# Routing results kept in a PSUM bank, two norms' roots in one chain, four score banks for the first pairs, and a new issue order

## The edit

- The router's tiles move in part from SBUF to bank 3 (`route`), so that most of its two-operand operations have one operand or the result in PSUM. Its steps go from 21 to 20 (a multiply is folded into the last one). They stand between the scaling of one group of attention and the product with the values of the next, since bank 3 is shared, and wait for that scaling.
- The roots of norm A of pair q and of norm S of pair q - 3 are one GpSimd chain on tiles twice as wide, at norm S's place.
- For the units before `DOUBLE` (46) the scores alternate between banks 0/1 and 6/7. A unit's scores then wait for the exponentials of the unit two before, not of the last one. In this stretch the experts' second product also alternates between banks 6 and 0. The first 24 units have their own places (`head_...`), with the scores four steps earlier.
- In several functions the order of the waits changes, and most places in `AT` move by a few steps.

```diff
+        gate_p, ties_p, equal_p, picked_p = (route(64 * k, TILES, NE) for k in range(4))
+        gmax_p, open_p = (route(256 + 16 * k, TILES, NG) for k in range(2))
...
+        ROOT_AS = root_buffers("as", 2 * TILES)
+        LN_A = ln_buffers("a", xn_a, a_h, ROOT_AS, 0)
+        LN_S = ln_buffers("n", xn_s, n_h, ROOT_AS, 1, S_LATE)
...
+        def as_root_gpsimd(pool, q):
+            if q >= S_LATE:
+                pool.wait_ge(LN_S["s_mv"], q - S_LATE + 1)
+            if q > S_LATE:
+                pool.wait_ge(LN_S["s_xn"], q - S_LATE)
+            if q < PAIRS:
+                pool.wait_ge(LN_A["s_mv"], q + 1)
+            if q:
+                pool.wait_ge(LN_A["s_xn"], min(q, PAIRS))
+            root_gpsimd(pool, ROOT_AS, q)
...
+        DOUBLE = (SCAN + AT["s_decay_scalar"] - 8) // 16 * 2
+        def score_bank(n):
+            return bank[6 + n % 2] if n < 2 * DOUBLE and n // 2 % 2 else bank[n % 2]
+        def exp_before_scores(m):
+            return 2 * m if m >= DOUBLE else 2 * (m - 1)
...
         def up_bank(n):
-            return bank[0] if n < FREE else bank[1]
+            if n >= FREE:
+                return bank[1]
+            m = (EXPERT + AT["m_up_tensor"] + EVERY * n) // 8
+            return bank[6] if m < DOUBLE and m % 2 == 0 else bank[0]
...
-            a_scale_vector=45, a_stats_vector=-89, a_end_vector=149, b_stats_vector=152,
-            m_route_vector=[167, 167, 167, 167, 169, 169, 169, 169, 170, 170, 170, 171, 172, 172,
-            173, 173, 174, 174, 174, 178, 178], m_end_vector=327, s_stats_vector=328,
+            a_scale_vector=45, a_stats_vector=-71, a_end_vector=149, b_stats_vector=152,
+            m_route_vector=[173, 173, 175, 176, 176, 178, 179, 179, 180, 181, 181, 181, 181, 181,
+            183, 183, 183, 183, 183, 183], m_end_vector=328, s_stats_vector=329,
...
+            head_scores_tensor=-4, head_max_vector=[-2, 1], head_exp_scalar=[3, 5],
+            head_turn_tensor=[6, 9], head_turn_scalar=[7, 12], s_read_gpsimd=4, m_weigh_gpsimd=8,
...
             if k == 0:
                 dve.wait_ge(m_exp, p + 1)
+                if groups_scaled(st):
+                    dve.wait_ge(a_on, groups_scaled(st))
...
-                nc.vector.tensor_tensor(ties[:, :, :, :].rearrange(flat_g), ties[:, :, :, :].rearrange(flat_g),
-                                        tie[:, :].unsqueeze(1).broadcast_to([P, TILES, NG * NG]), ALU.mult).then_inc(m_ch, 1)
+                nc.vector.tensor_tensor(ties_p, ties_p, tie[:, :].unsqueeze(1).broadcast_to([P, TILES, NG * NG]),
+                                        ALU.mult).then_inc(m_ch, 1)
...
             if p >= FREE_PAIR and (p, m) != (FREE_PAIR, 0):
+                act.wait_ge(s_h, at - 1)
                 act.wait_ge(s_z1, 1)
-                act.wait_ge(s_h, at - 1)
             elif at:
                 act.wait_ge(s_h, at)
+            act.wait_ge(s_in[n % RING], landed(p, n))
```

More of the change, by code:

```diff
@@ L1 @@
 import itertools
+import math
 from contextlib import ExitStack
@@ L170, in build, with route @@
         gz_t = [step[:, 2, :], step[:, 1, :]]
+        def route(lo, *shape):
+            ap = bank[3][:, lo:lo + math.prod(shape)]
+            if len(shape) == 1:
+                return ap
+            if len(shape) == 2:
+                return ap.rearrange("p (a b) -> p a b", b=shape[1])
+            return ap.rearrange("p (a b c) -> p a b c", b=shape[1], c=shape[2])
         gate = sb("gate", [P, TILES, NE])
@@ L175, in build, with ln_buffers, root_buffers @@
         picked = sb("picked", [P, TILES, NE])
-        equal = sb("equal", [P, TILES, NE])
         prefix = sb("prefix", [P, TILES, NE])
-        top8 = sb("top8", [P, TILES, 8])
-        few = sb("few", [P, TILES])
         gmax = sb("gmax", [P, TILES, NG])
         beats = sb("beats", [P, TILES, NG, NG])
-        ties = sb("ties", [P, TILES, NG, NG])
-        grank = sb("grank", [P, TILES, NG])
-        we = sb("we", [P, TILES, WROWS])
[L186 to L189, removed]
+        gate_p, ties_p, equal_p, picked_p = (route(64 * k, TILES, NE) for k in range(4))
+        ties = route(64, TILES, NG, NG)
+        gmax_p, open_p = (route(256 + 16 * k, TILES, NG) for k in range(2))
+        top8 = route(288, TILES, 8)
+        few = route(320, TILES)
+        we = sb("we", [P, TILES, WROWS])
+        def ln_buffers(name, xn, s_done, root=None, half=0, late=0):
+            r = root or root_buffers(name, TILES)
+            part = slice(half * TILES, (half + 1) * TILES)
+            return dict(st=sb("st_" + name, [P, TILES, 6]), root=r, late=late, mv=r["mv"][:, part, :], rstd=r["rstd"][:, part],
+                        nw=r["nw"][:, part], s_rstd=r["s_rstd"], xn=xn, s_st=sem(name + "_st"), s_mv=sem(name + "_mv"),
                         s_xn=sem(name + "_xn"), s_tr=sem(name + "_tr"), s_h=s_done)
+        def root_buffers(name, n):
+            return dict(mv=sb("mv_" + name, [P, n, 2]), sd=sb("sd_" + name, [P, n]), rstd=sb("rstd_" + name, [P, n]),
+                        nw=sb("nw_" + name, [P, n]), s_nw=sem(name + "_nw"), s_rstd=sem(name + "_rstd"))
         a_h, b_h, n_h, f_h = sem("a_h"), sem("b_h"), sem("n_h"), sem("f_h")
-        LN_A = ln_buffers("a", xn_a, a_h)
+        S_LATE = 3
+        ROOT_AS = root_buffers("as", 2 * TILES)
+        LN_A = ln_buffers("a", xn_a, a_h, ROOT_AS, 0)
         LN_B = ln_buffers("b", xn_b, b_h)
-        LN_S = ln_buffers("n", xn_s, n_h)
+        LN_S = ln_buffers("n", xn_s, n_h, ROOT_AS, 1, S_LATE)
         LN_F = ln_buffers("f", xn_s, f_h)
@@ L268, in build @@
         LAST_PAIR, FREE_PAIR = PAIRS - 1, PAIRS - 2
-        ROUTE_STEPS, EXPERT, EVERY = 21, 192, 8
+        ROUTE_STEPS, EXPERT, EVERY = 20, 192, 8
         SCAN = 388
@@ L300, in build @@
-            s_read_gpsimd=4, m_weigh_gpsimd=8, s_input_gpsimd=-3, a_root_gpsimd=-81,
-            b_root_gpsimd=154, s_root_gpsimd=328, f_root_gpsimd=521, s_step_vector=[368, 372],
+            a_out_tensor=[78, 144], a_out_scalar=[79, 146], s_end_vector=[448, 503],
+            a_spread_sync=[[-20, -45, -11, 5], [24, 30, 52, 73]], a_scatter_sync=[[-18, 9], [30,
+            74]], x_a_sync=-109, x_res_sync=101, a_store_sync=-37, m_store_sync=185,
+            m_fetch_sync=-7, s_rows_sync=376, s_rows_in_sync=[379, 392, 384, 388],
@@ new lines, in build @@
+            s_store_sync=[372, 375], s_fetch_sync=-13, f_store_sync=538, m_gate_tensor=1,
+            m_up_tensor=5, m_down_tensor=11, a_turn_tensor=[6, 10], a_values_tensor=39,
+            a_inverse_tensor=41, s_sum_tensor=6, a_turned_tensor=-46, a_keys_tensor=-40,
+            a_values_in_tensor=-35, a_query_tensor=-32, f_end_tensor=530, a_back_tensor=148,
+            b_turned_tensor=158, m_logits_tensor=164, m_weights_tensor=185, m_back_tensor=327,
+            s_turned_tensor=341, s_in_x_tensor=[348, 357], s_step_tensor=[363, 367],
@@ new lines, in build @@
+            s_rows_tensor=371, s_in_z_tensor=[390, 395], f_out_tensor=507, f_back_tensor=511,
+            f_turned_tensor=526, f_mix_tensor=527, s_decay_scalar=-1, m_tanh_scalar=3,
+            a_turn_scalar=[9, 12], a_exp_scalar=[3, 4], a_values_scalar=40, a_norm_scalar=-50,
+            a_turned_scalar=-42, a_keys_scalar=-38, a_values_in_scalar=-34, a_query_scalar=-29,
+            b_norm_scalar=158, b_turned_scalar=161, m_logits_scalar=164, m_weights_scalar=186,
+            m_end_scalar=325, s_norm_scalar=337, s_turned_scalar=344, s_conv_scalar=[350, 360],
@@ new lines, in build @@
+            s_conv_vector=[[348, 348, 351, 351], [359, 360, 360, 360]], s_silu_vector=[357, 364],
+            s_zgate_vector=[393, 398], f_res_vector=511, f_stats_vector=512, f_end_vector=532,
+            head_scores_tensor=-4, head_max_vector=[-2, 1], head_exp_scalar=[3, 5],
+            head_turn_tensor=[6, 9], head_turn_scalar=[7, 12], s_read_gpsimd=4, m_weigh_gpsimd=8,
+            s_input_gpsimd=-3, b_root_gpsimd=155, s_root_gpsimd=328, f_root_gpsimd=522,
+            s_step_vector=[369, 372],
@@ L319, in build @@
-                s_silu_vector=[314, 325], s_step_vector=[333, 340], s_zgate_vector=[405, 419],
-                s_end_vector=[418, 480], f_res_vector=506, f_stats_vector=512, s_root_gpsimd=285,
-                f_root_gpsimd=500,
+                m_store_sync=187, s_rows_sync=333, s_rows_in_sync=[348, 356, 356, 358],
+                s_store_sync=[332, 341], f_store_sync=527, a_back_tensor=150, m_weights_tensor=187,
+                m_back_tensor=278, s_turned_tensor=290, s_in_x_tensor=[300, 315],
@@ new lines, in build @@
+                s_step_tensor=[329, 331], s_rows_tensor=332, s_in_z_tensor=[396, 412],
+                f_out_tensor=494, f_back_tensor=506, f_turned_tensor=523, f_mix_tensor=524,
+                f_end_tensor=527, b_norm_scalar=159, b_turned_scalar=159, m_weights_scalar=190,
+                m_end_scalar=283, s_norm_scalar=293, s_turned_scalar=299, s_conv_scalar=[318, 324],
+                s_step_scalar=[332, 332], s_rows_scalar=336, s_z_scalar=[402, 414],
```

(121 more changed lines are left out.)

90 lines of the change are left out of this document (20 added, 70 removed).

## What the kernel has to compute

```python
h = layernorm(x) * (1 + ca) + sa                 # norm A
x = x + ga * attention(h)                        # 16 heads of 8, 4 key groups, relative positions, softmax over 256 keys
h = layernorm(x) * (1 + cb) + sb                 # norm B
s = sigmoid(h @ Wg.T)                            # router, 16 experts in 4 groups
# best 2 groups by their best expert, best 4 experts in those, weights s / sum * 2.5
x = x + gb * sum_e w_e * (W2[e] @ (silu(W1[e] @ h + b1) * (W3[e] @ h + b3)) + b2)
h = layernorm(x) * (1 + ca2) + sa2               # norm S
x = x + ga2 * mamba(h)                           # conv, 256 channels x 16 states, scan over 256 tokens
h = layernorm(x) * (1 + cb2) + sb2               # norm F
x = x + gb2 * tanh(h @ W @ A1 @ A2 + b)
```

## Where the time went without the edit

| what | value |
|---|---|
| device time, median of 3 | 2718.4 us (2712.68 to 2719.95) |
| the profiled execution | 2723.16 us, its span 2721.4 us |
| PE busy | 2139.4 us (79%) |
| VectorE (DVE) busy | 1956.9 us (72%) |
| GpSimd (POOL) busy | 1724.0 us (63%) |
| ScalarE (ACT) busy | 1624.3 us (60%) |
| chain that ended last | PE 30%, DVE 22%, POOL 16%, issue 14%, DMA 7%, ACT 7%, SPq 4% |

### Profiler output for the unedited kernel

How to read it: one execution, slowest core, us unless ns; L and a number is a source line. 1 busy time by engine, 2 the same in 40 slices (tenths; PEclk the granted TensorE clock), 3 DMA queues, 4 the chain that set the end, 5 groups by cost and what they waited for, 6 DMA issues and landing times.

```text
span 2721.4 us, 41804 instructions
## 1 busy us (share of the span) xinstructions
PE 2139.4 (79%) x11705; PEld 1002.0 (37%) x11840; DVE 1956.9 (72%) x3193; ACT 1624.3 (60%) x4159; POOL 1724.0 (63%) x2236
## 2 busy tenths in 40 slices
PE   4778988879798887878788887978888797877543
PEld 3344433434344333434343433434334343332110
DVE  2444658787786868777686868778587877778776
ACT  2655656666575666666566665757666566644442
POOL 1012258586776858577685857678585867777643
PEclk9889999999899999989899998989999899999665
DMA  7535395766667586665768676666857667454442
GB/s 141 90 61 102 58 177 109 148 129 143 122 112 156 104 158 127 147 125 117 136 120 166 121 133 126 127 130 124 164 109 146 127 140 129 97 127 128 118 117 69
DMA packets 534880, 338.84 MB, mean 125 GB/s; under 512 B 353929, under 2 KB 453177, under 8 KB 534201
## 3 DMA queue, kind: packets, MB, share of 16 engines
q1 hardware_dynamic: 534652, 336.16, 62.3%
HBM read 242.21 MB, written 26.74 MB: 99 GB/s over the span
## 4 chain that ended last, share of the span: by engine, by line
PE 30%; DVE 22%; POOL 16%; issue 14%; DMA 7%; ACT 7%; SPq 4%; POOLq 0%; ACTq 0%; DVEq 0%
DVE work L1241 6%; DMA bc<-bc_rows 5%; PE bank L623 5%; POOL work L1235 4%; POOL work L1248 4%; PE bank L909 3%; PE bank L954 3%; PE bank L651 3%; DVE nmax L631 3%; PE bank L1271 3%; POOL zh L967 2%; PE bank L972 2%; DVE step L1046 2%; PE bank L1072 2%; ACT probs L641 2%
## 5 line engine op out<-in xcount | busy, mean ns | idle before, releaser
L1235 POOL TENSOR_TENSOR work<-work,bc 128x512 f32<-128x512 f32 x512 | 658.5, 1292 | 188.7 <-PE bank L1271 132.7
L1241 DVE TENSOR_TENSOR_SCAN work<-bank,work 128x512 f32<-128x512 f32 x512 | 622.0, 1215 | 170.7 <-POOL work L1235 111.4
L1248 POOL TENSOR_TENSOR work<-work,bc 128x512 f32<-128x512 f32 x436 | 559.8, 1287 | 147.3 <-DVE work L1241 132.4
L967 POOL TENSOR_TENSOR zh<-zh,w_bc 128x512 f32<-128x512 f32 x256 | 326.9, 1277 | 403.4 <-DVE zh L960 403.1
L1224 ACT ACTIVATE bank<-work,neg_a 128x510 f32<-128x510 f32 x512 | 353.5, 691 | 370.1 <-DVE work L1241 349.5
L641 ACT ACTIVATE probs<-bank,nmax 128x256 f32<-128x256 f32 x1024 | 477.2, 479 | 69.2 <-DVE nmax L631 68.2
L631 DVE TENSOR_REDUCE nmax<-bank 128x2 f32<-128x512 f32 x512 | 336.0, 676 | 196.1 <-PE bank L623 195.9
L954 PE MATMUL bank<-h_b,w_t 128*128 128x512 f32 x512 | 293.7, 657 | 113.3 <-ACT probs L641 105.3
L651 PEld LDWEIGHTS bank<-ident,probs 128*128 128x128 f32 x2048 | 268.3, 151 | 293.8 <-issue 249.3
L659 ACT ACTIVATE probs_t<-bank 128x512 f32<-128x512 f32 x512 | 305.1, 596 | 106.6 <-PE bank L681 72.6
L623 PE MATMUL bank<-ke,q_all 64*64 64x256 f32 x4096 | 302.4, 413 | 84.4 <-DVE zh L960 47.8
(11 more groups left out here) (194 smaller groups left out, 2545.6 us busy)
## 6 DMA issues: line engine op xcount, KB each, us to landing
work<-dt_rows SPq DMA_DIRECT2D x256, 512.0 KB, 5.8
ke<-low SPq DMA_DIRECT2D x256, 256.0 KB, 5.8
w_bc<-w_rows_d SPq DMA_DIRECT2D x256, 256.0 KB, 5.1
q_all<-q_rows SPq DMA_DIRECT2D x1024, 8.0 KB
bc<-bc_rows SPq DMA_DIRECT2D x64, 256.0 KB, 8.4
x_in<-in_x SPq DMA_DIRECT2D x32, 256.0 KB, 5.5
dt_rows<-step SPq DMA_DIRECT2D x16, 512.0 KB, 3.5
dt_rows<-step SPq DMA_DIRECT2D x32, 256.0 KB, 2.5
```

What stands on the lines that cost most here:

```text
L967: nc.gpsimd.tensor_tensor(zh[:, n % 3, :], zh[:, n % 3, :], w_bc[:, n % WB, :], ALU.mult).then_inc(m_p, 1)
L1235: nc.gpsimd.tensor_tensor(hb[at % HB], ring[n % RING][:, 1, :], bc[:, s, :], ALU.mult).then_inc(s_dbx, 1)
L1241: nc.vector.tensor_tensor_scan(hb[at % HB], decay_bank(p, m)[:, :], hb[at % HB], 0.0, ALU.mult, ALU.add).then_inc(s_h, 1)
L1248: nc.gpsimd.tensor_tensor(hb[at % HB], hb[at % HB], bc[:, SG + batch(m)[2], :], ALU.mult).then_inc(s_hc, 1)
```

## Expected

The prediction took in-order hand-overs between VectorE, PE and GpSimd to bound the steady part. It summed 28 us there and 12 us at the start to about 40 us, less a few, for 2682 us, between 2648 and 2714 us.

## Measured

Change in run time: -5.7%.

The kernel takes 2563.36 us (median of 4, 2556.56 to 2567.09) where the kernel before, timed beside it, took 2717.21 us. The ratio is 0.943, 95% interval 0.941 to 0.945: 154 us less. The prediction was 2682 us with a range of 2648 to 2714 us, so the direction was right and the size was not.

A forecast was written before the change was run, and what follows sets the result against it.

The forecast's parts named there:

- the shared root: On GpSimd: one chain of some 16 operations of 0.21 us goes, about 3.4 us a pair, and its gaps between.
- why the router was slow: Router on VectorE: slow operations wait for the SBUF port GpSimd holds; PSUM operands save an estimated 5 us a pair.
- that most of it would be given back: Steady pairs: much of the router's and root's saving returns in the next wait; 2 us of a period kept, 28 us over 14.
- The premise that no engine is full: Steady part: PE is busiest, but in-order hand-overs between three nearly loaded engines set the period of a pair.
- the moved places: Whole kernel: moving the places in the table was counted as zero, as was the order of the waits.
- the four banks: Start, only attention: four banks hide ScalarE's idle 2.04 us; 0.5 us of a unit counted, 12 us over 24 units.
- the next 22 units: Between units 24 and 46: PE is nearly full, so nothing was counted.
- The feared loss: Steady pairs: squeezed router delays the next values' product and weights' transposes some 2 us a pair; slower had chance 0.08.
- The way to 2735 us: The strongest way to the other side: the router between two groups sharing bank 3 eats the gain and more.

## Looking back

### Why the prediction was too small

**The measured cause.** Of the 154 us, 85 us come from the router's tiles in PSUM, where its small VectorE operations no longer wait for SBUF behind GpSimd's: with the tiles back in SBUF and nothing else changed, the kernel took 2647.9 instead of 2563.4 us. The new places (the steps of the table at which the engines issue their pieces) are worth 48 us by themselves: the kernel before with them, norm A's left where they were, took 2671.8 us. The rest, 24 us between that kernel and the one with the tiles in SBUF, belongs to what else changed, the shared root, the four score banks and the waits among it. Putting norm A's root apart again in the changed kernel cost 23 us, and the old order of the waits nothing (2566.3 us). These steps were measured in different surroundings and sessions, so they need not add up exactly. The 85 us hold for the tiles at the new places; no run had them in PSUM at the old ones.

**Right: why the router was slow, and how much it would save.** The prediction read operations of 1.0 to 1.1 us beside one of 0.23 us of the same width as a wait for SBUF that GpSimd held, and estimated 5 us a pair. They fell to 0.21 to 0.23 us, and the router's operations from 12.7 to 6.4 us of a steady pair. With the tiles back in SBUF, each of 97 slow router operations on VectorE ended 0.08 to 0.09 us after the GpSimd operation that it met; with one operand or the result in PSUM such an operation took 0.23 us in the middle of one. The Trainium skill, "SBUF — State Buffer", section "SBUF: two separate sides", says that VectorE and GpSimd take one pair of ports under an exclusive lock for a whole instruction, when VectorE has two SBUF inputs or a 2-port mode. The traces agree: these waits ended with one whole GpSimd operation of 1.26 to 1.33 us.

**Wrong: that most of it would be given back.** The prediction kept 2 us of a pair for router and root together, 28 us over 14 pairs, since a chain through several engines would run into the next wait. In fact putting the tiles back in SBUF lengthened the router by 7.2 us of a steady pair (13.6 against 6.4 us, summed over its operations) and the pair by 6.5 us (151.7 against 145.2 us), or 85 us in all. So about nine tenths showed. With the root's 1.8 us of a pair, the two together gave 8.3 us where 2 us were counted. The premise that no engine is full holds for the mean of a pair (VectorE 76% before), not for the stretch of the router: there VectorE was idle for 2.2 of 38.7 us before and 2.4 of 33.8 us after. The scan, the maximum and the gate's products stood between the router's steps on VectorE, and with the tiles in SBUF PE was idle there 5.9 us longer, and GpSimd 6.9 us. This step failed by the most.

**Wrong: the moved places counted as zero.** The places of the transfers alone brought 39 us in the kernel before. There, in the first two units of a pair, GpSimd waited 2.6 us for the scan's ring and 1.5 us for its rows (means of ten pairs). Norm F's root, behind those operations, came late, 12.3 us after the pair's first scores. ScalarE, and then PE, stood for it, PE for 3.9 us on average, and the second of the 16 units of a pair's attention took 14.9 us. With the transfers' places changed the root came after 8.5 us, PE's wait was 1.0 us and the unit took 10.1 us. Moving norm F's own transposes and the second exponential instead changed nothing (2717.7 us). The prediction's rows were one head unit, the router, and single steps of the steady chain. The long unit would have shown in a list of the units' lengths in one pair, and the chain of waits of the kernel before, in the same stretch of 1200 to 1360 us from which those single steps came, had the late transfer of the rows in it, ahead of norm F's root:

```profile
1296.00 10.93 DMA bc<-bc_rows
...
1310.22 0.21 POOL nw_f L471
...
1314.58 1.26 ACT y_x L487 x3
1315.97 1.09 PE bank L494 x4
```

**Roughly right: the shared root.** The prediction counted 3.4 us of GpSimd time a pair; with norm A's root apart again the trace shows 3.2 us more, and 1.8 us more of the pair's period (147.0 against 145.2 us).

**Not settled: the four banks.** The prediction counted 12 us over the first 24 units. The head fell by 13.0 us, from 137.7 to 124.7 us. But with the new places on two banks it was 131.7 us already (134.0 us with norm A's root elsewhere), and three other kernels with four banks had 130.4 to 131.3 us. Single traces of a load-bound head can't tell some six microseconds. In the next 22 units, where the prediction counted nothing, the four kernels with four banks took 158.8 to 160.8 us and the six with two 163.0 to 165.5 us. No run changed the banks alone.

**The feared loss didn't come.** The way to 2735 us was a router squeezed between two groups, holding up their shared bank. In the changed kernel the four units around it take 33.8 us against 38.7 us before.

### What to carry to other kernels

Find the mean time of small VectorE operations beside their shortest: 1.1 us beside 0.22 us at equal shape was a wait here, and an operand or the result in PSUM removed it. Where every engine runs a fixed list, list the lengths of a period's equal units before estimating: of the 16 units of a pair two took 15 us and the others 7 to 12 us; one of the two was the router's, and the other was a late hand-over that moving transfers removed. Price a saving by the engine's idle time in the stretch where it falls and not by its share of the whole: where VectorE was idle for 2 of 39 us, nine tenths of the saved time showed.

### What the runs showed of the hardware that was not expected

A wait of PE cost more than its own length. The stretches of the kernel before around the wait for norm F (the columns are the stretch, its length, busy us and instructions of PE, PEld, DVE, ACT and POOL, the granted clock, the DMA engines' share, and GB/s):

```profile
1307.00:1311.60 4.60, 4.03 (x12) 1.85 (x13) 4.16 (x6) 3.36 (x9) 3.91 (x9) 1.00 1.07 185
1311.60:1316.00 4.40, 0.03 (x2) 0.06 (x1) 0.00 (x0) 1.82 (x5) 3.71 (x11) 0.83 0.45 23
1316.00:1318.30 2.30, 2.30 (x6) 1.42 (x7) 0.00 (x0) 2.30 (x8) 2.30 (x3) 0.50 0.46 18
1318.30:1322.40 4.10, 4.10 (x24) 1.80 (x22) 2.46 (x3) 1.43 (x3) 3.45 (x4) 0.63 1.02 119
```

PE ran at the granted clock 1.00 (2.4 GHz), stood for 4.4 us, and came back at 0.50 (1.2 GHz). The expert's product behind the wait took 1.91 us and the four transposes 1.06 us; in the changed kernel, after no such wait, they took 1.02 and 0.60 us. Over the two steady pairs the granted clock rose from 0.95 to 0.97.

A root of 16 operations of 0.2 us can cost more by its place than by its length: in the kernel before, the new places with norm A's root at -63 took 2699.7 us, and with it at -81 2671.8 us (its statistics moved with it), 28 us for two numbers in the table.
